# The opening of a decoder layer: where convolution and softplus are computed, and in what order the first batch is made ready

## What was changed

- The input projection is one matmul per 512 columns. The last tap with the bias is a scaled Identity on ScalarE from PSUM; the other three are multiply-adds on VectorE, from PSUM into `u_sb`; Silu follows in place.
- Softplus: Abs and Exp of each half, then Log of both halves. The positive part goes straight into `delta` on VectorE; the rounding correction is made by GpSimd, batch by batch (`fix_log`); VectorE adds the log and forms `du` batch by batch (`finish_delta`), batch 0 ahead of the loop, the others behind the scans of g = 1, 2, 3.
- Queries, keys, values and input transpose of batch 0 are interleaved with this on TensorE. VectorE takes q, k and v of batch 0 out of PSUM (ScalarE before). The first scores wait for the reads of PSUM, no longer for `du` of both halves.
- In the loop, `decay(1)`, `skip(0)` and `decay(2)` come after the exponentials of group 0 on ScalarE; `skip(1)` comes at m = 4; the second half of `split_bc` and two of the corrections run on GpSimd inside batch 0.
- Loads: ctx in two halves; five of the loads are issued from ScalarE's queue. Two matmuls on the identity run first on TensorE. C rows of half 1 are stored after the first four loads of C rows are issued.

```diff
-            pool.wait_ge(zeroed, 2 + DA)
+            def fix_log(b):
+                th = b // BH
+                pool.wait_ge(exp_rdy, th + 1)
+                fix, e = of_batch(e_fix, b), of_batch(e_abs, b)
+                link(pool.tensor_scalar(fix, e, 1.0, -1.0, ALU.add, ALU.add))
+                link(pool.tensor_tensor(fix, fix, e, ALU.subtract))
+                pool.wait_ge(relu_rdy, HALVES * (th + 1))
+                pool.tensor_tensor(delta[:, b], delta[:, b], fix, ALU.subtract).then_inc(fixed_rdy, 1)
+
+            pool.wait_ge(zeroed, 1 + DA)
             pool.wait_ge(ones_rdy, 1)
-            for th in range(TH):
-                split_bc(th)
+            split_bc(0)
+            fix_log(0)
+            fix_log(1)
...
+                    if b == 0 and m < 2:
+                        fix_log(2 + m)
+                    elif b == 0 and m == 4:
+                        pool.wait_ge(y_sum, 5)
+                        split_bc(1)
...
+            act.dma_start(win_raw, in_proj_w.rearrange("(h p) d -> p h d", p=P)).then_inc(ld_win, 16)
+            act.dma_start(convw_sb[:], conv_w.rearrange("(h p) k -> p h k", p=P)).then_inc(ld_win, 16)
+            with nc.allow_non_contiguous_dma(reason="256 values, one to a partition"):
+                act.dma_start(vec_sb[:, 0, :], conv_b.rearrange("(h p) -> p h", p=P)).then_inc(ld_win, 16)
+            for i, w in ((0, Wq), (1, Wk)):
+                act.dma_start(w_raw[:, i], w.rearrange("(c p) n -> p c n", p=P)).then_inc(ld_attn, 16)
+            act.wait_ge(consts, 1)
+            act.activation(recip[:, 0, 0:1], ident[:, 0:1], ACT.Silu)
...
+            def last_tap(i):
+                act.wait_ge(proj_ps, i + 1)
+                act.wait_ge(ld_win, 48)
+                half = i % HALVES
+                act.activation(u_of(i), input_bank(i).rearrange("p (b s) -> p b s", b=BH), ACT.Identity,
+                               bias=vec_sb[:, 0, half:half + 1], scale=convw_sb[:, half, DC - 1:DC]).then_inc(tap_rdy, 1)
+
+            def activate_conv(i):
+                act.wait_ge(conv_rdy, i + 1)
+                act.activation(u_of(i), u_of(i), ACT.Silu).then_inc(u_rdy, 1)
...
+            def magnitude(th):
+                act.wait_ge(delta_ps, HALVES * (th + 1))
+                act.activation(e_abs[:, th], psS[:, HALVES * th:HALVES * (th + 1), :], ACT.Abs).then_inc(abs_rdy, 1)
+
+            def exponential(th):
+                act.wait_ge(abs_rdy, th + 1)
+                act.activation(e_abs[:, th], e_abs[:, th], ACT.Exp, scale=-1.0).then_inc(exp_rdy, 1)
+
+            def logarithm(th):
+                act.wait_ge(exp_rdy, th + 1)
                 act.activation(e_log[:, th], e_abs[:, th], ACT.Ln, bias=1.0).then_inc(log_rdy, 1)
...
-            for half in range(HALVES):
-                activate_conv(0, half)
+            last_tap(0)
+            last_tap(1)
+            last_tap(2)
+            activate_conv(0)
+            last_tap(3)
             take_wT(0)
-            take_xdbl(0)
-            for half in range(HALVES):
-                activate_conv(1, half)
+            activate_conv(1)
             take_wT(1)
-            take_xdbl(1)
-            softplus_parts(0)
+            take_first_xT()
+            activate_conv(2)
+            take_dt(0)
+            activate_conv(3)
+            magnitude(0)
+            take_dt(1)
+            exponential(0)
+            act.wait_ge(ld_small, 16 * 3)
             act.activation(A_sb[:], A_sb[:], ACT.Exp).then_inc(A_rdy, 1)
             act.wait_ge(A_rdy, 1)
             act.mul(A_sb[:], A_sb[:], -1.0).then_inc(A_rdy, 1)
             act.wait_ge(A_rdy, 2)
+            magnitude(1)
+            exponential(1)
+            logarithm(0)
+            logarithm(1)
 
...
             act.wait_ge(du_rdy, 1)
             decay(0)
-            decay(1)
-            softplus_parts(1)
-            take_xT(0)
-            act.wait_ge(pick_rdy, 2)
-            take_q(0)
-            take_k(0)
-            take_v(0)
-            act.wait_ge(u_rdy, TH * HALVES)
-            act.wait_ge(D_rdy, 1)
-            skip(0)
-            skip(1)
-
             for b in range(B):
                 f = b - 1
                 for m in range(NP):
                     g = NP * b + m
-                    if g + 2 < STEPS:
-                        if g + 2 == 2 * NP:
-                            act.wait_ge(du_rdy, TH)
+                    if 0 < g < STEPS - 2:
+                        if (g + 2) % NP == 0:
+                            act.wait_ge(du_rdy, (g + 2) // NP + 1)
                         decay(g + 2)
                     G = GROUPS * b + m
                     for r in range(GH):
@@ -735,6 +772,11 @@
                             exponentials(G, r)
                     if 1 <= m <= 4:
                         take_o(G - 1)
+                    if g == 0:
+                        decay(1)
+                        act.wait_ge(D_rdy, 1)
+                        skip(0)
...
+            def other_taps(i):
+                th, half = divmod(i, HALVES)
+                b = slice(BH * th, BH * (th + 1))
+                x_ps = input_bank(i).rearrange("p (b s) -> p b s", b=BH)
+                dve.wait_ge(tap_rdy, i + 1)
+                dve.wait_ge(ld_win, 48)
+                for k in range(1, DC):
+                    ins = dve.scalar_tensor_tensor(
+                        out=u_sb[:, b, half, k:], in0=x_ps[:, :, 0:S - k], scalar=convw_sb[:, half, DC - 1 - k:DC - k],
+                        in1=u_sb[:, b, half, k:], op0=ALU.mult, op1=ALU.add)
+                    if k < DC - 1:
+                        link(ins)
+                ins.then_inc(conv_rdy, 1)
+
...
             def take_bc(th):
                 cols = slice(th * BANK, (th + 1) * BANK)
-                bank = (psO if th else psT)[0:3 * BC, :]
+                bank = xdbl_bank(th)[0:3 * BC, :]
                 dve.wait_ge(xdbl_ps, th + 1)
                 dve.tensor_copy(bc_parts[:, cols], bank).then_inc(bc_hi_rdy, 1)
+                dve.tensor_scalar(bc_half[0:BC, cols], bank[0:BC, :], 0.5, None, ALU.mult).then_inc(half_rdy, 1)
                 dve.wait_ge(bc_hi_rdy, th + 1)
                 dve.tensor_tensor(bc_r[0:3 * BC, cols], bank, bc_parts[:, cols], ALU.subtract).then_inc(bc_rest_rdy, 1)
 
...
-            def steps(th):
-                b = slice(BH * th, BH * (th + 1))
-                one, log = e_one[:, th], e_log[:, th]
-                dve.wait_ge(exp1_rdy, th + 1)
-                link(dve.scalar_tensor_tensor(out=one, in0=one, scalar=1.0, in1=e_abs[:, th], op0=ALU.subtract,
-                                              op1=ALU.subtract))
-                dve.wait_ge(log_rdy, th + 1)
-                link(dve.tensor_tensor(log, log, one, ALU.subtract))
+            def positive_part(th):
                 for half in range(HALVES):
                     i = th * HALVES + half
-                    dve.wait_ge(delta_ps, i + 1)
-                    ins = dve.scalar_tensor_tensor(
-                        out=delta[:, b, half, :], in0=psS[:, i, :].rearrange("p (b s) -> p b s", b=BH), scalar=0.0,
-                        in1=log[:, half].rearrange("p (b s) -> p b s", b=BH), op0=ALU.max, op1=ALU.add)
-                link(ins)
+
+                    dve.wait_ge(abs_rdy, th + 1)
+                    dve.tensor_scalar(delta[:, BH * th:BH * (th + 1), half, :],
+                                      psS[:, i, :].rearrange("p (b s) -> p b s", b=BH), 0.0, None, ALU.max
+                                      ).then_inc(relu_rdy, 1)
+
+            def take_wT(i):
+                dve.wait_ge(wT_ps, i + 1)
+                dve.tensor_copy(wT[:, i], two(psB)).then_inc(wvo_rdy, 1)
+
+            def finish_delta(b):
+                dve.wait_ge(fixed_rdy, b + 1)
+                dve.wait_ge(log_rdy, b // BH + 1)
+                link(dve.tensor_tensor(delta[:, b], delta[:, b], of_batch(e_log, b), ALU.add))
                 dve.tensor_tensor(du[:, b], delta[:, b], u_sb[:, b], ALU.mult).then_inc(du_rdy, 1)
 
...
+            other_taps(0)
+            other_taps(1)
+            take_ssm()
+            other_taps(2)
+            other_taps(3)
+            dve.wait_ge(ld_small, 16 * 3)
+            dve.tensor_scalar(vec_sb[:, 1, :], vec_sb[:, 1, :], 0.5, None, ALU.mult).then_inc(D_rdy, 1)
             take_bc(0)
+            positive_part(0)
             take_bc(1)
-            for i in (2, 3):
-                dve.wait_ge(wT_ps, i + 1)
-                dve.tensor_copy(wT[:, i], two(psY)).then_inc(wT_rdy, 1)
-            steps(0)
+            take_wT(2)
+            take_first_q()
+            positive_part(1)
+            take_wT(3)
+            take_first_k()
+            take_first_v()
+            finish_delta(0)
 
...
                 for m in range(NP):
                     g = NP * b + m
                     multiply_b(g)
+                    if g == 0:
+                        maxima(0)
                     scan(g)
-                    if g == 0:
```

(101 more changed lines are left out.)

165 lines of the change are left out of this document (72 added, 93 removed).

## The computation

```
ctx -> xi = in_proj_w @ ctx                                  # per batch: 256 channels x 256 steps
xc = depthwise causal conv of xi over time, 4 taps, conv_w (256, 4)
u = silu(xc + conv_b)
dt_lo, Bm, Cm = split(x_proj_w @ u)                          # 8, 16 and 16 rows
delta = softplus(dt_proj_w @ dt_lo + dt_proj_b)
for t: state = state * exp(delta_t * A) + (delta_t * u_t) * B_t      # A = -exp(A_log)
       y_t = sum_n state * C_t
y = (y + D * u) * silu(z)                                    # z is x after the first layer norm
```

## Baseline

| what | us |
|---|---|
| time before, median of 3 (range) | 450.21 (450.17 to 450.51) |
| the profiled execution, its own time | 453.51 |
| its span in the profile | 451.8 |
| PE busy | 349.1 (77%) |
| DVE busy | 241.9 (54%) |
| POOL busy | 230.5 (51%) |
| ACT busy | 216.2 (48%) |

### Profiler output for the unedited kernel

The page is one execution under the profiler, slowest core; times in us unless marked ns, Lnnn a source line. Parts: engine busy times, 40 slices in busy tenths (PEclk is TensorE's granted clock), DMA queues, the critical chain, the costliest instruction groups (busy, mean ns, idle before and its releaser), DMA issues. The chain is left out here.

```text
span 451.8 us, 5697 instructions
## 1 busy us (share of the span) xinstructions
PE 349.1 (77%) x1806; PEld 209.1 (46%) x1806; DVE 241.9 (54%) x427; ACT 216.2 (48%) x497; POOL 230.5 (51%) x221
## 2 busy tenths in 40 slices
PE   5992168768587858778576959599999999999842
PEld 3440144445244634446243524256666666666531
DVE  4025645779867796958897767412222222222224
ACT  2237776786677948777696410122222222222103
POOL 2021317669988799678988830413333333332105
PEclk9996595899678985989698679899999999999967
DMA  6004001013411161113310694001111111111062
GB/s 184 21 3 97 23 1 23 33 41 112 144 48 38 56 210 49 46 48 115 118 49 25 238 367 139 24 23 48 46 48 47 48 46 48 46 45 37 23 197 94
DMA packets 29438, 34.46 MB, mean 76 GB/s; under 512 B 4058, under 2 KB 23810, under 8 KB 29410
## 3 DMA queue, kind: packets, MB, share of 16 engines
q1 hardware_dynamic: 26114, 27.02, 19.1%
q0 software_dynamic: 2208, 6.03, 4.5%
q10 hardware_dynamic: 1088, 1.05, 0.7%
HBM read 28.92 MB, written 5.18 MB: 75 GB/s over the span
## 5 line engine op out<-in xcount | busy, mean ns | idle before, releaser
L484 POOL TENSOR_TENSOR experts<-experts,c_rows 128x1024 f32<-128x1024 f32 x31 | 73.4, 2368 | 40.6 <-DVE experts L902 40.5
L1508 PE MATMUL psS<-experts,delta 128*128 x184 | 86.5, 593 | 0.5 <-ACT delta L776 0.5
L902 DVE TENSOR_TENSOR_SCAN experts<-experts,psD 128x512 f32<-128x512 f32 x64 | 74.3, 1202 | 0.0
L547 POOL DMA_INDIRECT z_out<-delta,row_out x23 | 22.7, 988 | 88.5 <-ACT delta L790 88.5
L638 ACT ACTIVATE experts<-delta,A_sb 128x255 f32<-128x255 f32 x128 | 54.7, 516 | 2.4 <-DVE du L877 2.2
L1301 PE MATMUL psT<-ident,probs_at 128*128 128x128 f32 x192 | 37.9, 331 | 19.9 <-ACT probT L678 19.9
L1124 DVE COPY u_sb<-psD 128x512 f32<-128x512 f32 x23 | 15.9, 691 | 68.7 <-PE psD L1518 68.7
L893 DVE TENSOR_TENSOR psD<-du,psD 128x512 f32<-128x512 f32 x64 | 41.5, 687 | 13.6 <-PE psD L1260 13.3
L495 POOL TENSOR_TENSOR y_sb<-y_sb,experts 128x512 f32<-128x512 f32 x31 | 39.4, 1270 | 13.0 <-ACT y_sb L626 10.7
L1508 PEld LDWEIGHTS psS<-experts,delta 128*128 128x128 f32 x184 | 33.1, 190 | 24.3 <-issue 23.2
L487 POOL TENSOR_TENSOR experts<-experts 128x512 f32<-128x512 f32 x31 | 40.0, 1290 | 2.4
(11 more groups left out here) (228 smaller groups left out, 576.2 us busy)
## 6 DMA issues: line engine op xcount, KB each, us to landing
c_rows<-c_dram SPq DMA_DIRECT2D x32, 256.0 KB, 3.4
experts<-in_L_ffn_w_gate_dram SPq DMA_DIRECT2D x8, 512.0 KB, 5.8
experts<-in_L_ffn_w_up_dram SPq DMA_DIRECT2D x8, 512.0 KB, 6.7
experts<-in_L_ffn_w_down_dram SPq DMA_DIRECT2D x8, 512.0 KB, 8.0
x_in<-in_x_dram SPq DMA_DIRECT2D x4, 256.0 KB, 5.0
x_rows<-x_sb SPq DMA_DIRECT2D x4, 256.0 KB, 2.5
probs_at<-z_out SPq DMA_DIRECT2D x4, 256.0 KB, 5.1
c_rows<-z_out ACTq DMA_DIRECT2D x4, 256.0 KB, 6.0
```

Of the source, the lines that this page charges most:

```text
L484: pool.tensor_tensor(states[:, g % ST], states[:, g % ST], c_rows[:, g % CR].rearrange("p n (o s) -> p n o s", o=1).broadcast_to([P, 2, HA ...
L902: dve.tensor_tensor_scan(states[:, g % ST, n].rearrange("p h s -> p (h s)"), dA[:, g % DA, n].rearrange("p h s -> p (h s)"), psD[:, n, :], ...
L1508: ins = pe.matmul(psS[:, bank, :], xgT[:, s % 2, k, :], gate_up_of(bass.ds(e, 1), i)[:, k, :], start=(k == 0), stop=(k == FC - 1))
```

## Expected

The prediction took the serial opening ahead of the batch loop as wholly on the path: 450.2 us, less 26 for the shorter opening, plus 4 for ScalarE and 1 for VectorE and GpSimd in batch 0, gives 429 us, range 421 to 439.

## Measured

Faster: a run takes 4.5% less time than it did.

The kernel takes 430.88 us after the change (median of 4, 430.77 to 431.48) against 450.36 us for the kernel before beside it (median of 4, 450.17 to 454.15): ratio 0.9551, 95% interval 0.95 to 0.9602. That is 19.5 us by medians. The two profiled executions differ by 22.1 us of span (451.8 and 429.7), because the profiled execution of before was a long one of its kind (453.51 us, where the median is 450.2). All that follows on where the time went compares the two profiles; in which stage the kernel before lost its extra 3.3 us isn't known.

A forecast was written before the change was run, and what follows sets the result against it.

The forecast's parts named there:

- The opening sets when the steady loop over groups g of states starts: Ahead of the batch loop: a serial chain on TensorE, ScalarE and VectorE, wholly on the path; loop starts at 65.41 us.
- Its gain, 26 us, with that multiply near 39: Opening: the multiply of g = 1 comes near 39 us against 65.41, 26 us earlier.
- the price that had been taken from a multiply of the same shape: Opening, VectorE: twelve added multiply-adds at about 0.65 us each, 8 us, partly beside the one matmul.
- the last Silu: Opening, ScalarE: its start should move from 27.83 us to near 18.
- du of batch 0: Opening, VectorE: expected near 32 us, with the multiply of g = 1 near 39.
- beside each other: Opening: the second softplus, then q, k and v, stood in series behind the first scan; now they run in parallel.
- The 4 us to come back for ScalarE's longer list in batch 0: Batch 0, ScalarE, busy 11.00 of 14 us: decay(1) and both skips now lie inside it, counted as 4 us lost.
- GpSimd's extra 10 us fill idle time, 1 us allowed: Batch 0: GpSimd's extra 10 us and VectorE's finishing of three batches (4 us) mostly fill idle time; 1 us allowed.
- The rest only shifts: Rest of the kernel: moves earlier unchanged, with no further gain or loss.
- The sum: Whole kernel: 450.2 - 26 + 4 + 1 = 429 us.
- The way to end slower, a lower granted clock in the loop: Loop, TensorE: at 0.6 of full clock each of four batches grows some 7 us, ending near 457; slower had chance 0.04.

## Afterwards

### Why the prediction was right

The forecast was 429 us, within 421 to 439; 430.88 was measured.

**The opening sets when the steady loop over groups g of states starts, and all of its length counts.** Right. The multiply of delta * u with a row of B in the second group (g = 1) came at 39.49 us instead of 65.41, and nearly all of this lead was still there in the last group of the loop, g = 31, at 233.88 instead of 256.46.

**Its gain, 26 us, with that multiply near 39.** Right: 25.9 us, at 39.49. The steps on the way were a little off and cancelled. The multiply-adds of the convolution on VectorE cost 0.755 us each (4.53 us for six), not 0.65, the price that had been taken from a multiply of the same shape; the last Silu began at 19.15, not 18, and the first multiply, right behind du of batch 0, at 34.32, not 32. The time from there to the multiply of g = 1 was 5.2 us where the forecast had 7.

**What makes it.** The main cause of the measured gain (430.88 us against 450.36) is this shorter opening, and no single part of the change carries it. Put back alone, the convolution as four matmuls on TensorE costs 8.4 us at the multiply of g = 1 (439.49 us in all); finishing delta and du by whole halves on VectorE, with the scores waiting for them, costs 6.9 us there; the second softplus half behind the first 4.3 us there and 6.2 in all (437.05). These three sum to 19.6 of 25.9. The other 6 were not taken apart: the remaining pieces are the interleaving of q, k and v, and their move to VectorE. The sizes are rough, for two kernels with the same opening code had this multiply at 39.49 and at 36.55 us: from 20 to 24 us the granted clock was 0.65 in one and 1.00 in the other, and one VectorE operation took 1.76 us against 0.69. The first two pieces were measured with the higher clock; against 36.55 they are 11.3 and 9.8 us.

Not each piece that shortens the opening shortens the kernel. The one with delta and du by whole halves took 432.19 us in all, no more than the sets of runs differ from 430.88: finishing by batch with GpSimd's help gained 6.9 us at g = 1 and had given back 5.8 of them at g = 11.

In the other direction the new order alone, made in the kernel before, gave 4.5 us at that multiply. Its last Silu still started at 28.31 us, its logs ended at 46.17, and then VectorE finished four batches in one piece, to 54.04 us, ahead of the first scores. With all of the change but the convolution the lead at g = 1 was 17.6 us, with all but the finishing by batch 19.1, so the order needs both beside it. The forecast saw the gain in the second half and q, k and v running "beside each other" and gave the cutting up of delta no price of its own.

**The 4 us to come back for ScalarE's longer list in batch 0.** This step failed. One more set of decay factors and the skips (D * u into y), now inside that batch, cost nothing: the lead was 25.9 us at g = 1 and 26.3 at g = 9, and the windows of that batch are 49.70 us long before and 49.30 after. The busy share of a start stage, 11.00 of 14 us, was read as if each further microsecond would lengthen it. But the first maxima now come ahead of the first scan, so ScalarE begins its exponentials at 37.37 us, 2.1 us ahead of the multiply of g = 1; before they began at 66.45, 1.0 us behind it. Between the multiplies of g = 1 and g = 9 ScalarE was busy only 1.8 us more than before (37.07 and 35.31).

**GpSimd's extra 10 us fill idle time, 1 us allowed.** This failed too, in the other direction. They did fill the idle time, and used it up: between the multiplies of g = 1 and g = 9 GpSimd was busy 35.67 of 49.70 us before and 46.71 of 49.30 after. The price appeared one batch later, in a small operation behind the long ones in its queue. The factors of the first layer norm began at 94.19 us, though their statistics were done at 83.8; ScalarE waited 4.29 us for them, VectorE 2.14 us for the gating, and the next scores came 1.1 us later again. Between g = 9 and g = 11 the lead fell from 26.3 to 22.7 us. With the two rounding corrections that GpSimd makes inside the loop left out it fell by 0.7 instead of 3.6. (That kernel took 427.28 us, but 2.9 us of its lead lay ahead of g = 1, where its code is the same.) Of the seven changed kernels the four with these corrections in the loop lost about 3 to 5 us there, the three without 0.7 at most. The idle share was read at the start of batch 0 (6.90 of 14 us), where GpSimd has room, and not at its end, where the kernel before already ran it without a gap from 105.11 to 115.15 us.

**The rest only shifts.** Right: from g = 11 to g = 31 both kernels take 125.0 us, and from there to the end 195.3 and 195.8.

**The sum.** It counted 26 gained and 5 given back. The profiles show 26.3 gained, 3.6 given back at g = 9 to 11 and 0.5 behind the loop, 22.1 in all; by medians it is 19.5, since the profiled execution of the kernel before was 3.3 us above its median, where in the kernel isn't known. The size of what came back was about right and the engine was the wrong one, so the closeness of the total owes something to luck.

**The way to end slower, a lower granted clock in the loop.** It didn't come as feared: the clock was 0.86 before and 0.80 after in batch 0, where one drop between g = 5 and g = 6 cost about 1.5 us against a nearly equal kernel that kept 1.00 there, and the same 0.85 from g = 11 to g = 31, with the same length.

**One thing could have been read beforehand.** The Trainium skill, "SBUF — State Buffer", section "Who interferes with whom", says that a VectorE operation with two SBUF inputs contends with a GpSimd operation that reads SBUF, and that the order of issue decides which of the two blocks. The traces agree for this pair: the product du = delta * u on VectorE took 1.76 us when it began 0.05 us behind a subtraction on GpSimd, and 0.69 us when it began 0.20 us ahead of it. The new element-wise work on GpSimd beside such operations on VectorE had this price too, about 1.1 us once in this opening.

### What to carry to other kernels

Price work that moves to a half idle engine by the queue it stands in: what else must that engine deliver behind it, when, and who waits for it; the bill may come a batch later and at a small operation. A new order alone frees little (4.5 us here) while a long chain still stands ahead of the first use. A piece that gains at the first marker can lose it again later: follow it to the end of the loop before you credit it, as with the 6.9 us gained and 5.8 given back here. When several parts of a change shorten one chain, lay markers (here one multiply per group) side by side for both kernels: two lists of starts show where a lead is won and where it is lost, which busy shares don't. Know their spread first: the same opening code gave starts 2.9 us apart.

### What the runs showed of the hardware

- VectorE's 128x512 float32 product of two SBUF tensors took 0.69 us when it began 0.20 us ahead of a GpSimd subtraction of SBUF tensors, and 1.76 us when that had begun 0.05 us earlier; in another kernel, with 0.01 us between them, 1.80. It was the difference of 0.25 us in the order of arrival, in two otherwise almost equal kernels, that decided which engine paid.
- The same 38 matmul records took 6.15 us of TensorE at a granted clock of 0.71 and 4.53 at 1.00, in the same place of two kernels that differ only in load queues; 1.00 is the upper level, 2.4 GHz; within the slower stretch the clock was at the lower one (0.50) for 3.3 us. What TensorE did before was the same in both: in the 4.1 us ahead of the multiply of g = 4 it was busy 1.87 and 1.88 us, at 1.00 in both, and only then the clock fell in one of them. 1.5 us of time went with it. In the same way two kernels with the same opening code had 0.65 and 1.00 from 20 to 24 us, and the same four matmuls took 2.72 and 1.96 us. The kernel before ran from 448.78 to 455.3 us over its executions, so a single profile can lie 3 us off its kernel's median.
- A switch of ScalarE between Exp and Ln costs 1.28 us of table load and next to nothing around it: the load at 29.24 us ended at 30.52, and the logs began at 30.53. The Trainium skill, "ScalarE: Activation LUTs", section "What ACT_TABLE_LOAD costs", has about 1283 ns for the load itself, and the trace agrees with that figure; it adds a drain of about 1380 ns for each switch, which this stretch of the trace doesn't show, and the measurement decides here.
